# Constants in three parts, the first norm by halves, batch 0's rows beside the last image tiles, and VectorE roots in the last two batches

### What is the reference?

```python
h = tok(x, W1, b1, W2, b2, W3, b3)        # 16 images of 56x56 with 64 channels:
                                          # t = unfold3x3(x); s = sigmoid(relu(t W1 + b1) W2 + b2); (t * s) W3 + b3
h = concatenate([h, txt(x_txt, ...)], 1)  # 77 tokens: embedding + table, 6 layers of
                                          # x += attention(layernorm(x)); x += gelu(layernorm(x) w1 + b1) w2 + b2
h = h + attn(layernorm(h), ...)           # rmsnorm, linear attention over 3213 rows, rmsnorm, residual
h = h + ffn(layernorm(h), ...)            # gate -> 8 experts, each row goes to one slot of one expert
return h
```

### Which lines change?

The constants become three lists with a semaphore each: ten for the text, nine for the image tiles (the first tile's load comes behind two of them), and the rest, for which VectorE waits beside the last tiles. The first norm runs on batches 0 to 7 ahead of the tiles, on 8 to 15 beside tiles 0 to 2. The last four tiles become those of batches 12 to 15; the text rows are stored in two halves, and batch 0 is loaded, centred, squared and scaled beside the last four tiles. For the last two batches, roots that GpSimd took with `pow` are taken by VectorE (a shift, a subtraction, three Newton rounds), and 9 of the 27 squares of the last batch go from ScalarE to VectorE. The first four expert tiles' numbers and weights are loaded before the wait for the last scatters. Some buffers change places, so that those that are now filled early share none with the image stage. What the moved parts compute is as before.

```diff
-        consts = [(ident[:], ident_d), (w1c[:], tw1), (w2c[:], tw2), (w3c[:], tw3), (b1c[:], tb1), (b2c[:], tb2), (b3c[:], tb3),
...
+        text_consts = [(posi[:], pos_ids), (vocab[:], vocab_d), (toki[:], x_txt), (tabs[:], table_d), (embs[:], emb), (iws[:, 0:1], iw),
+                       (iws[:, 1:2], pw), (lnw[:, 2, :], ln1w[0]), (lnw[:, 3, :], ln1b[0]), (ident[:], ident_d)]
...
+            for dst, src in image_consts[0:2]:
+                sp.dma_start(dst, src).then_inc(z["i_consts"], 16)
             load_tile(0, 0, 0)
+            for dst, src in image_consts[2:]:
+                sp.dma_start(dst, src).then_inc(z["i_consts"], 16)
             load_tile(1, 1, 0)
+            for dst, src in consts:
+                sp.dma_start(dst, src).then_inc(z["consts"], 16)
...
+            sp.wait_ge(z["ln_out"], LN_LAST - 1)
+            store_text(0)
+            for n in range(4):
+                i = LAYERS * PER_LAYER + n
+                b, g = tile_place(LAYERS, n)
+                if n == 0:
+                    for par in range(2):
+                        sp.wait_ge(stored[par], 16 * (LAYERS * PER_LAYER // 2) + 16)
+                    sp.wait_ge(z["h_text"], 16)
+                    load_x(0, 0)
+                if n < 2:
+                    sp.wait_ge(z["prod_done"], NCH * i + NCH)
+                    load_tile(n % 2, *tile_place(LAYERS, n + 2))
+                store_tile(i, n % 2, b, g)
+            load_x(1, 1)
...
+            firsts = [tile_number(q) for q in range(4)]
+            for q in range(4):
+                load_experts(firsts[q], q)
             for par in range(2):
                 sp.wait_ge(scat[par], 16 * CH * (NB // 2) + 16)
             for q in range(4):
-                load_r(q, q)
+                load_rows(firsts[q], q)
...
             conv(0, 0, 1)
+            pe.wait_ge(z["embd"], 4)
             half_layers(pe, step)
+            pe.wait_ge(z["consts"], ALL_CONSTS)
...
-                if post1:
+                if post1 and not is_last(b):
                     pool.wait_ge(z["p_ss"], b)
                     gp.tensor_tensor(rr2[:, :], vv2[:, :], halfneg[0:CP, 0:CH], ALU.pow).then_inc(z["p_pow"], 1)
...
-                if post1:
+                if post1 and not is_last(b + 1):
                     pool.wait_ge(z["p_v3"], b)
                     gp.tensor_tensor(rr3[:, :], vv3[:, :], halfneg[0:CP, 0:CH], ALU.pow).then_inc(z["p_pw3"], 1)
...
                 if n == 1:
-                    ln_variance(2 * K + 1, GB, NB)
+                    ln_variance(2 * K + 2, GB, NB)
+                    sum_x(cp0, -1, 1, -1)
                 if n == 2:
                     dve.wait_ge(z["ffw"], FFW * LAYERS)
-                    ln_scale(2 * K + 1, 0, GB, NB)
+                    ln_scale(2 * K + 2, 0, GB, NB)
                     add_bias2(K, 1)
+                    centre_x(-1, 1)
+                if n == 3:
+                    root_x(cp0, -1, 1, False)
+                    scale_x(-1, 1)
+                    factor_x(cp0, -1, 1)
...
+            def inverse_root(o, v):
+
+                n = nt[:, 0:CH]
+                tail.after(ve.tensor_scalar(o.bitcast(I32), v.bitcast(I32), 1, None, ALU.logical_shift_right))
+                tail.after(ve.tensor_scalar(o.bitcast(I32), o.bitcast(I32), -1.0, MAGIC, ALU.mult, ALU.add))
+                for _ in range(3):
+                    tail.after(ve.tensor_tensor(n, o, o, ALU.mult))
+                    tail.after(ve.scalar_tensor_tensor(n, n, -0.5, v, op0=ALU.mult, op1=ALU.mult))
+                    tail.after(ve.scalar_tensor_tensor(o, n, 1.5, o, op0=ALU.add, op1=ALU.mult))
```

More of the change, by code:

```diff
@@ L199, in early_fusion @@
         ctx = outer
[L202 to L205, removed]
         XR = [sb(f"XR{i}", [CP, CH, C]) for i in range(2)]
@@ L211, in early_fusion @@
         QT = [sb(f"QT{i}", [P, N]) for i in range(2)]
+        HE = [sb(f"HE{i}", [P, 2, 2, PAIR]) for i in range(2)]
+        WE = [sb(f"WE{i}", [P, WPK]) for i in range(4)]
+        R = [sb(f"R{i}", [SP_, 4, RW]) for i in range(4)]
+        XE = [sb(f"XE{i}", [P, PAIR]) for i in range(2)]
+        X = [sb(f"X{i}", [CP, CH, C]) for i in range(2)]
+        XC = sb("XC", [CP, CH, C])
+        SQ = sb("SQ", [CP, CH, C])
+        XN = sb("XN", [CP, 2 * NP, C])
         FS = [sb(f"FS{i}", [CP, CH]) for i in range(2)]
@@ L261, in early_fusion @@
         IDX = [sb(f"IDX{i}", [SP_, 4], I32) for i in range(4)]
-        WE = [sb(f"WE{i}", [P, WPK]) for i in range(4)]
         YTS = sb("YTS", [P, PAIR])
@@ L330, in early_fusion @@
         FFW = 144
+        LN_LAST = 4 * LAYERS + 1
         def held_over(t, final=False):
@@ L363, in tile_place @@
         def tile_place(l, n):
-            return (n, l) if n < NB else (4 + 2 * l + n - NB, GROUPS - 1)
+            if l == LAYERS:
+                return NB - 4 + n, GROUPS - 1
+            return (n, l) if n < NB else (2 * l + n - NB, GROUPS - 1)
         TA, TB, T2, CTX = 4, 5, 6, 7
@@ L381, in first, with is_last @@
             return isinstance(G, int) and G < n
+        MOST_ACT = 18
+        def is_last(b):
+            return isinstance(b, int) and b >= NB
         def lagged(b, par, g, n, grp, post1):
@@ L429, in _ @@
         def _(sp):
-            for dst, src in consts:
-                sp.dma_start(dst, src).then_inc(z["consts"], 16)
+            for dst, src in text_consts:
+                sp.dma_start(dst, src).then_inc(z["t_consts"], 16)
             def load_tile(par, b, g):
@@ L483, in _ @@
                     store_tile(i, n % 2, b, g)
[L484 to L496, removed]
             def load_x(b, par):
@@ L500, in load_x, with store_text @@
                              h_f[bass.ds(b * (N * C), N * C)].rearrange("(p f) -> p f", p=CP)).then_inc(x_in[par], 16)
+            def store_text(g):
+                sp.dma_start(h_d.rearrange("(b n) c -> n b c", b=NB)[IMG:N, GB * g:GB * g + GB, :],
+                             XNt[:, GB * g:GB * g + GB, :]).then_inc(z["h_text"], 16)
+            sp.wait_ge(z["ln_out"], LN_LAST - 1)
[13 more added lines that the diff above has]
+            load_x(1, 1)
+            sp.wait_ge(z["ln_out"], LN_LAST + 1)
+            store_text(1)
             def store_h(b, par):
@@ L505, in store_h @@
                              ROW[par][:, :, 0:C]).then_inc(z["o_st"], 16)
-            load_x(0, 0)
-            load_x(1, 1)
+            for par in range(2):
+                sp.wait_ge(stored[par], 16 * (56 + 1))
+            sp.wait_ge(z["h_text"], 32)
             sp.wait_ge(z["f_xr"], 1)
@@ L521, in _, with tile_number, load_experts, load_rows @@
                 store_h(b, b % 2)
[L524 to L529, removed]
+            def tile_number(i):
+                return sp.value_load(used_d[bass.ds(i, 1), 0:1], min_val=0, max_val=E * TILES_E - 1)
+            def load_experts(tile, q):
+                sp.dma_start(WE[q][:, :], experts_d[tile // TILES_E]).then_inc(e_in[q], 16)
+            def load_rows(tile, q):
                 sp.dma_start(R[q][:, :, :].rearrange("p j c -> p (j c)"),
@@ L532, in load_r @@
                              ).then_inc(e_in[q], 16)
-                sp.dma_start(WE[q][:, :], experts_d[e]).then_inc(e_in[q], 16)
+            def load_r(i, q):
+                tile = tile_number(i)
+                sp.wait_ge(z["e_o"], i - 3)
+                load_rows(tile, q)
+                load_experts(tile, q)
             sp.wait_ge(z["wpk"], 80)
@@ L641, in text_values, with embed @@
                 last.then_inc(z["pv_done"], 1)
-            pe.wait_ge(z["consts"], ALL_CONSTS)
+            def embed(g):
+                pe.wait_ge(z["emb_oh"], g + 1)
+                for b in range(GB * g, GB * g + GB):
+                    last = mm(PS[0:SEQ, 1 + g, C * (b - GB * g):C * (b - GB * g) + C], tokf[:, SEQ * b:SEQ * b + SEQ], embs[:, :])
+                last.then_inc(z["emb_mm"], 1)
+            pe.wait_ge(z["t_consts"], TEXT_CONSTS)
             pe.wait_ge(z["emb_oh"], 1)
             for c in range(8):
[L647 to L651, removed]
+                mm(PS[0:SEQ, 3, 0:C], poh[:, c, :], tabs[:, c, :], start=(c == 0), stop=(c == 7))
+            embed(0)
+            embed(1)
+            pe.wait_ge(z["i_consts"], IMAGE_CONSTS)
             def ffn_turn(k, g):
-                wait_first(z["ln_out"], k * 2 + 2)
+                wait_first(z["ln_out"], k * 2 + 3)
                 for m in range(4):
@@ L1018, in chain_tanhs @@
                 gelu(k, 0)
-            act.wait_ge(z["consts"], ALL_CONSTS)
+            act.wait_ge(z["i_consts"], IMAGE_CONSTS)
+            relu(0)
+            square_ln(0, 0, GB)
             act.wait_ge(z["dinit"], 1)
-            relu(0)
-            square_ln(0)
             def probs_out(j):
@@ L1052, in step @@
                         next_hidden(i)
-                        if chain and t == 1:
-                            square_ln(k * 2 + 1, b0, b0 + GB)
+                        if t == 1:
```

(183 more changed lines are left out.)

71 lines of the change are left out of this document (17 added, 54 removed).

### What did one profiled run look like?

One profiled execution on the slowest core, in us unless ns is written; L12 is line 12 of the kernel. 1 busy time (PEld: TensorE's weight loads), 2 busy tenths in 40 slices (PEclk: granted clock), 3 DMA queues, 4 the chain that ended last, 5 costly groups with the idle time before them and its releaser, 6 DMA issues.

```text
span 2839.5 us, 53958 instructions
## 1 busy us (share of the span) xinstructions
PE 2283.3 (80%) x18477; PEld 1619.5 (57%) x18477; DVE 1997.0 (70%) x4497; ACT 1601.8 (56%) x4030; POOL 1260.9 (44%) x1143
## 2 busy tenths in 40 slices
PE   4999999999999999499888888888870466666673
PEld 3776766777777776377666666766660233333331
DVE  4677777767777776478888888888852366666664
ACT  2555555555555555166667666676651465566653
POOL 1001110001100110002777777777778577777777
PEclk9999999999999999598888887888775687888877
DMA  3322323223232232001211121111111233332221
GB/s 89 100 81 81 89 82 93 82 81 90 84 92 81 81 89 75 30 13 36 55 39 41 39 51 38 32 33 42 29 17 18 59 92 84 85 86 73 62 62 29
DMA packets 211237, 178.31 MB, mean 63 GB/s; under 512 B 104151, under 2 KB 189382, under 8 KB 211031
## 3 DMA queue, kind: packets, MB, share of 16 engines
q1 hardware_dynamic: 176151, 158.92, 20.4%
q0 software_dynamic: 34880, 16.62, 3.1%
HBM read 114.99 MB, written 73.50 MB: 66 GB/s over the span
## 4 chain that ended last, share of the span: by engine, by line
PE 39%; issue 22%; POOL 21%; DVE 9%; DMA 5%; ACT 3%; POOLq 1%; SPq 0%; DVEq 0%; ACTq 0%
PE PS L563 34%; POOL slots_scratch L1244 16%; POOL out L1274 4%; DMA out<-OE,IDX 4%; PE PS L633 2%; ACT S L982 1%; PE PS L612 1%; POOL rr L1258 1%; DVE QT L1764 1%; DVE QT L1761 1%; DVE QT L1763 1%; DVE OE L1765 1%; PE PS L617 1%; DVE QT L1754 1%; DVE QT L1758 1%
## 5 line engine op out<-in xcount | busy, mean ns | idle before, releaser
L1244 POOL DMA_INDIRECT slots_scratch<-ROW,SLOT x432 | 536.1, 1241 | 129.6 <-issue 129.6
L1274 POOL DMA_INDIRECT out<-OE,IDX x436 | 457.9, 1050 | 151.7 <-issue 117.4
L1334 DVE SCALAR_TENSOR_TENSOR TS<-S,PA 128x448 f32<-128x448 f32 x448 | 269.1, 621 | 126.8 <-ACT S L982 126.5
L982 ACT ACTIVATE S<-PS,b2c 128x448 f32<-128x448 f32 (+1 forms) x560 | 316.5, 628 | 66.3 <-PE PS L563 64.6
L563 PE MATMUL PS<-WQ,XNT 64*119 64x128 f32 x2592 | 297.4, 336 | 19.4
L982 ACT ACTIVATE RX<-R 126x64 f32<-126x64 f32 x436 | 156.3, 429 | 265.1 <-DMA WE<-experts_scratch 265.1
L1231 POOL COPY XB<-XNt 77x128 f32<-77x128 f32 x96 | 50.1, 522 | 575.7 <-PE PS L563 481.5
L563 PEld LDWEIGHTS PS<-WQ,XNT 64*119 64x119 f32 x2592 | 220.5, 214 | 106.6 <-PE PS L563 70.5
L563 PE MATMUL PS<-H,w2c 64*128 64x224 f32 x2240 | 279.5, 376 | 0.0
L1218 POOL TENSOR_TENSOR strs<-st,halfneg 77x8 f32<-77x8 f32 (+1 forms) x25 | 42.1, 1685 | 453.0 <-DVE st L1307 453.0
L563 PE MATMUL PS<-TS,w3c 128*64 128x224 f32 x2240 | 231.4, 353 | 0.0
(11 more groups left out here) (236 smaller groups left out, 5164.7 us busy)
## 6 DMA issues: line engine op xcount, KB each, us to landing
PA<-in_x_pad SPq DMA_DIRECT2D x224, 145.0 KB, 2.9
PB<-in_x_pad SPq DMA_DIRECT2D x224, 116.0 KB, 2.8
WE<-experts_scratch SPq DMA_DIRECT2D x109, 193.5 KB
slots_scratch<-zeros SPq DMA_DIRECT2D x96, 178.5 KB, 2.8
R<-slots_scratch SPq DMA_DIRECT2D x109, 133.9 KB
X<-h_scratch SPq DMA_DIRECT2D x16, 803.2 KB
out<-ROW SPq DMA_DIRECT2D x16, 803.2 KB
h_scratch<-OT SPq DMA_DIRECT2D x112, 112.0 KB, 1.9
```

What stands on the lines that cost most here:

```text
L982: return nc.scalar.activation(o, i, f, **kw)
L1244: gp.indirect_dma_start(out=slots_d[:, :], out_offset=bass.IndirectOffsetOnAxis(ap=SLOT[par][:, j:j + 1], axis=0), in_=ROW[par][:, j, :], ...
L1274: gp.indirect_dma_start(out=out_rows, out_offset=bass.IndirectOffsetOnAxis(ap=IDX[q][:, k4:k4 + 1], axis=0), in_=OE[q][:, k4, :], in_offse ...
L1334: ve.scalar_tensor_tensor(TS[0:m, c, :].rearrange("p (r w) -> p r w", w=HW), S[0:m, c, :].rearrange("p (r w) -> p r w", w=HW), 1.0, views( ...
```

### How long did it take before?

| what | before |
|---|---|
| median of 3 runs | 2845.67 us |
| profiled execution, its own time | 2841.59 us |
| its span | 2839.5 us |
| PE busy | 2283.3 us (80%) |
| DVE busy | 1997.0 us (70%) |
| ACT busy | 1601.8 us (56%) |
| POOL busy | 1260.9 us (44%) |
| chain that ended last | PE 39%, issue 22%, POOL 21%, DVE 9%, DMA 5%, ACT 3% |

### What was expected?

The prediction took three stretches, in each of which one chain sets the end while engines behind it idle, as the bound. Savings of 18 + 16 + 14.5 + 2 = 50.5 us led to 2795 us, range 2781 to 2812.

### Faster or slower?

The edit saved 1.5% of the run time.

The kernel after takes 2802.18 us (median of 4 runs, 2799.52 to 2805.74) against 2844.69 us of the kernel before, run beside it: 42.5 us less, a ratio of 0.9851 with a 95% interval of 0.9834 to 0.9868. The profiled execution took 2803.17 us, its span is 2801.3 us.

The account below looks back on a forecast made before the run.

Parts of the forecast that it names:

- Opening: Start of the kernel up to TensorE's first text transpose at 49.58 us: earlier constants and a halved norm save 18 us.
- the wait for constants: In the opening, engines wait 18.29 us for 39 constants; the first ten should be there some 13 us earlier.
- The norm on half of the batches: Ahead of the first text transpose, the norm works on 8 instead of 16 batches, saving some 6 us.
- the second half of the norm: The norm's other half falls beside image tiles and costs about 1 us.
- Tail: End of attention, up to GpSimd's last slot scatter: three powers leave GpSimd, saving 14.5 us; VectorE's replacements have slack.
- First expert loads ahead of the last scatters: First expert loads, issued ahead of the scatter's end, give about 2 us.
- Middle: From final text norm to batch 0's transposes, 24.6 us of store, load and normalisation: 16 us saved.
- small products: In the middle, with batch 0 ready earlier, only some 2 us of these stay between norm and transposes.
- about 6 us: Middle's giveback: 10 us VectorE work and a ScalarE square in the last four tiles, X load ahead of a tile load.
- End: From the first output scatter to the span's end: 0 us predicted; what is won earlier carries to the end.

### Why the prediction came close, and where it was off

The change saved 42.5 us (2844.69 to 2802.18 us), against a forecast of 50.5 us. The main cause is that two chains behind which everything stood were shortened, and the image and attention stages behind them only moved: the opening gave 20 us and the tail of attention 15 us. Putting either back cost 12.3 us (one wait for all constants) and 15.9 us (the roots on GpSimd). The third part, batch 0's preparation beside the last tiles, gave 3.6 us where 16 were forecast, and that is the miss; putting it back cost 6.2 us.

- Opening, forecast 18 us: the total was right, its split in part luck. The first text transpose came 21.1 us earlier (49.58 to 28.47), and 20.0 us of it were still there at the end of the text layers. With VectorE again waiting for all constants, that transpose came 13.8 us later and the kernel took 12.3 us more, so the wait for constants was the forecast 13 us. The norm on half of the batches, forecast at some 6 us, gave 3.8 us: from the end of the first convolution to the transpose it is 7.9 us where it was 11.8. Another 3.6 us, which the forecast didn't have, lie between the constants' landing and the end of that convolution (13.6 us where it was 17.2). The text layers behind took 1.1 us longer; the forecast had 1 us there for the second half of the norm, and no run isolated it.
- Tail, forecast 14.5 us: right. With the three roots back on GpSimd and nine squares back on ScalarE the kernel took 2818.03 us, 15.9 us more. GpSimd scatters without a pause there, and each power of 4.7 us stood between two scatters, 14.0 us in all. VectorE's eleven small operations instead take 2.4 us (from 2118.63 to 2121.02), and the last batch's slots are ready at 2128.8, some 19 us before GpSimd comes to them (27 scatters of 1.39 us, the last at 2184.11).
- First expert loads ahead of the last scatters, forecast 2 us: 2.2 us by the profiles, from the last slot scatter to the first output scatter. No run isolated it.
- Middle, forecast 16 us, measured 3.6 us: this is the step that failed, and in it one term. The forecast took 24.6 us of store, load and normalisation off the chain, left 2 us of small products, and let "about 6 us" come back for added work on VectorE and ScalarE and a load of X ahead of a tile load. The first two came out (2.3 us are left); what came back was 18.7 us, by which the final norm ended later behind the last softmax transposes (60.4 us, 41.7 before). With X not transferred there at all, and the same work beside the tiles, the norm ended after 48.0 us: the work and all else that the change adds there cost 6.4 us, and the distance from the softmax transposes to batch 0's transposes was 50.3 us, 16.0 us shorter than before. So the forecast fits a kernel without that transfer. The transfer cost the other 12.4 us: TensorE waited 9.1 us for a tile load that stood behind it, and the 48 matmuls after that wait took 7.88 us, where they took 4.96 us with batch 0's preparation put back behind the tiles. Issuing X behind that tile load, and nothing else, shortened the distance from 62.7 to 54.4 us and took the kernel to 2795.94 us.
- The rows had the means to see it. Before, a tile load landed 2.9 us after its issue and TensorE had it with no wait; a load of X, with a second right behind it, took 7.84 us. A load of X ahead of a tile can cost the tile several microseconds, and tiles follow every 6.7 us.
- End, forecast no change: the profiled execution lost 2.9 us in the expert stage. The 436 output scatters took 1057 ns each, 1050 before, which is 3 us; in other variants that leave this stage as it is it was 1046 to 1056, so it varies without a cause that was found.

By the profiled executions the change gave 38.2 us: the opening 2 us and the tail 1 us above the forecast, the middle 12 us and the end 3 us below it. The other 4.3 us of the 42.5 lie in no stretch that can be named: the profiled execution lay 3.1 us below the median of its kernel before and 1.0 us above it after.

### What carries over to other kernels?

Where an early transfer is moved beside work that is fed by small loads, ask which load it stands ahead of in the queue and how much slack that load has; issue the bulk behind the loads that the next step needs. Here what was won in a one-time chain at the start, and at a serial engine at a stage's end, came through to the end almost in full (12.3 of 13.8 us, and 15.9 us where the profiles show 15.5), because what lies behind them only moves. When several parts are changed together, events that both kernels have show what each part gave, and a run that undoes one part checks it.

### What did the runs show of the hardware that was not expected?

The 803 KB of X held up the tile loads issued behind it by more than the forecast allowed. The profile's part on transfers for 1090 to 1112 us, in the kernel after (count, KB each, median us from issue to landing):

```profile
PA<-in_x_pad SPq DMA_DIRECT2D x4, 145.0 KB, 6.0
PB<-in_x_pad SPq DMA_DIRECT2D x4, 116.0 KB, 6.7
```

The same stretch with no transfer of X beside the tiles:

```profile
PA<-in_x_pad SPq DMA_DIRECT2D x4, 145.0 KB, 2.8
PB<-in_x_pad SPq DMA_DIRECT2D x4, 116.0 KB, 2.7
```

The median more than doubled, and the longest took 10.8 us. The Trainium skill's page "DMA: Bandwidth & Descriptors" (Queues, rings and completion order) says that each DMA engine consumes its descriptors in ring order; the trace agrees, since the tile load behind X was late and, with X issued behind it, TensorE's wait for that tile fell from 9.1 to 0.9 us, as with no load of X beside the tiles.
